# Statistics a step earlier, zero fills issued later, and the token norm's root moved from GpSimd to VectorE

## The chip, the core and the metric

The program runs on one core of a Trainium2 chip. Its engines are TensorE (PE, with its weight loads as PEld), VectorE (DVE), ScalarE (ACT), GpSimd (POOL) and SyncE (SP, which issues DMAs); all transfers run on the core's 16 DMA engines. The metric is the time of one execution in device microseconds. The profile is one execution taken by the hardware profiler; its span runs from the first to the last instruction.

## The reference

One layer on `x` of shape (4, 64, 64, 256), float32:

```python
def _ln_c(v, eps=1e-6): ...          # mean/variance over the 256 channels
x = x + dcnv2(_ln_c(x), ...)         # offsets by a 3x3 convolution (27 outputs),
#   g = base + patch + offset; four corners of xp at floor(g), floor(g)+1, bilinear weights,
#   times sigmoid(mask): bil[b,h,w,k,c] for nine taps k; out = bil.reshape(.., 9*256) @ kernel + bias
t = tokens(x)                        # 16384 tokens of 256
t = t + moe(_ln_t(t, eps=1e-5))      # _moe returns tokens + sum over the top 2 of 8 experts
#   logits = tokens @ router_w.T; weights = top-2 of the softmax, renormalised
#   per expert: (gelu(tokens @ w1[e] + b1[e]) @ w2[e] + b2[e])
x = t.reshape(x.shape)
```

## The kernel before

**Units.** An image has 4096 pixels, 32 tiles of 128. Four tiles (512 pixels) are a block in stage one and a "super" in what follows: 8 per image, 32 in all. The convolution of a super is 18 slots (9 taps times two pairs of tiles), so there are 576 slots, and every engine's program is one loop over slots in which each stage stands at a fixed offset. Slot numbers below are these; a super's own slots are 0 to 17.

**Stage one** (`stage_one` on each engine, four parts per step, so a step is four slots) prepares the blocks: SP loads 512 KB of `x` (`load_block`, L315); DVE takes statistics (L691, L695, L698); POOL raises variance plus eps to the power -0.5 (L435); DVE makes the shift (L703); ACT normalises in place (L521); SP writes the block four times into the table of corner pairs in DRAM (L346); PE turns it (L886), convolves it to offsets (L911, L916), shifts (L894); ACT copies (L509, L515); DVE adds biases (L710). Half an image later DVE turns offsets into corner indices and weights, the plan (`half_math`, L640 to L670), and SP writes it to DRAM (L334). Constants SCALE to OFFS_ADD say how many steps behind its statistics each piece of a block's work stands; A_FIRST steps run ahead of slot 0, the rest one for every four slots, up to about slot 124.

**A slot of the convolution:** POOL issues two indirect gathers of 512 KB (L454) for slot q once DVE has done slot q-5 (ring of ten buffers); ACT scales the first corner (L553) and, behind it in the same slot, copies the turned pair of slot q-2 (L558); DVE adds the other three corners in six instructions (L861, with sums in PSUM from slot 129 on); PE turns the pair one slot later (L1014) and multiplies three slots later (L942, eight per slot). Indices and weights of nine slots come by one plan load (L360), which SP issues at slots 9, 18, 27 and so on, after DVE has finished the slot before.

**Between supers.** At slot 4 of the next super DVE adds the residual (L723), takes statistics (L620, L623) and adds eps (L729, `eps_done`). POOL at its slot 9 waits for that and computes `rstd` by a power (L444); DVE at slot 8 normalises (L827 to L833, waiting for `rstd_done`), PE turns (L956) and makes router logits (L962), DVE at slot 14 picks the top two and sorts each group of tokens. A group is mostly four supers (72 slots). POOL scatters a group's token rows twice each into a sorted buffer in DRAM (`usort`, two of them used in turn; L471), starting 24 slots after the group's last super; SP loads sorted tiles (L419), PE and ACT run the expert (L1004, L1030, L983, L986, L569, L588, L598), SP writes `ysort` (L408), POOL gathers results (L485), DVE combines (L823).

**Zero fills.** The sorted buffers have padding rows, so all 40 pieces of 256 KB (20 of each buffer) are first written with zeros, from a zeroed SBUF tile `xin[:, 2]` (L357). SP issues two at every stage-one step from slot 0, behind that step's table writes and load and ahead of what else stands in the slot, to slot 76. POOL's first scatter and SP's first tile load wait for all 40.

SP's DMA queue is in order: an issue that is held delays those behind it.

## Time and profile before

| what | value |
| --- | --- |
| median of 3 runs | 2541.29 us (2536.61 to 2545.01) |
| the profiled execution | 2538.45 us |
| its span | 2536.6 us |
| PE, DVE, ACT, POOL busy | 91%, 75%, 61%, 68% of the span |
| mean granted TensorE clock | 0.974 of full speed |

The span is 1.85 us short of its execution's own time; the profiled execution is 2.84 us below the median. Busy time of POOL leaves out the steady 0.3 us between two of its DMA issues. In views, a row in square brackets ends with the engine's idle time before the work and with who ended it. "SPq" rows are SP's DMA issues, and their duration is how long the issue held the queue.

### The profile page before, as it was taken

Reading aid. Unit: us, or ns where it says so; the run is one execution under the profiler, and the core shown is the slowest. Engines: PE = TensorE matmul, PEld = TensorE weight load, DVE = VectorE, ACT = ScalarE, POOL = GpSimd, SP = SyncE. Lnnn points to the kernel's source line nnn. Section 1 sums busy time; section 2 is a strip of 40 time slices with the busy share of each in tenths; the row PEclk is TensorE's granted clock in tenths of the full one; section 3 lists DMA queues with packets and bytes.
Section 4 is the critical chain, followed back from the end, with each engine's and each line's share of the span. In section 5 each row is a group of like instructions: output and inputs, shape, how many; then the busy total and the mean of one; then the engine's idle time right before and its main releaser. Section 6 shows DMA issues by size and latency. Waiting matters only on the chain.

```text
span 2536.6 us, 48627 instructions
## 1 busy us (share of the span) xinstructions
PE 2315.0 (91%) x14358; PEld 2073.4 (82%) x14358; DVE 1913.8 (75%) x5552; ACT 1548.6 (61%) x3744; POOL 1718.9 (68%) x1735
## 2 busy tenths in 40 slices
PE   6799998968999999899999999999989998899895
PEld 6788897856888888888888887888888887788795
DVE  4788898868787789778887888777967887676343
ACT  4554554535666676567766676666656765566464
POOL 1665764777557777777777777777777777755545
PEclk9899999989999999999999999999999999999998
DMA  9999999989999999999999999999999998997566
GB/s 313 362 394 396 394 406 366 310 324 349 341 323 353 375 385 367 341 356 396 376 342 355 382 377 347 345 375 378 351 348 359 388 371 299 337 339 232 174 204 181
DMA packets 369424, 869.60 MB, mean 343 GB/s; under 512 B 49160, under 2 KB 178440, under 8 KB 368912
## 3 DMA queue, kind: packets, MB, share of 16 engines
q0 software_dynamic: 190464, 671.20, 71.4%
q1 hardware_dynamic: 177440, 193.70, 22.5%
q8 instruction: 124, 2.03, 0.3%
q10 hardware_dynamic: 1264, 1.59, 0.2%
q14 instruction: 132, 1.08, 0.1%
HBM read 724.43 MB, written 141.90 MB: 342 GB/s over the span
## 4 chain that ended last, share of the span: by engine, by line
PE 35%; DMA 23%; DVE 15%; POOL 12%; issue 7%; ACT 5%; ACTq 1%; SPq 1%; POOLq 0%; DVEq 0%
DMA arena<-corner_table,plan_st 15%; PE psum L942 12%; POOL arena L454 8%; PE psum L1030 7%; PE psum L986 6%; DVE psum L861 5%; DMA xin<-usort 5%; DVE arena L861 5%; PE psum L1014 3%; POOL usort L471 2%; DMA yg<-ysort,pos 2%; PE psum L1004 2%; POOL yg L485 1%; DMA plan_st<-plans 1%; PE psum L911 1%
## 5 line engine op out<-in xcount | busy, mean ns | idle before, releaser
L454 POOL DMA_INDIRECT arena<-corner_table,plan_st x1152 | 1143.2, 992 | 501.6 <-issue 243.4
L942 PE MATMUL psum<-wc_sb,bt 128*128 128x256 f32 x4608 | 1110.7, 384 | 29.9 <-ACT bt L558 29.7
L861 DVE SCALAR_TENSOR_TENSOR psum<-arena,plan_st,psum 128x256 f32<-128x256 f32 x1788 | 742.2, 483 | 305.8 <-ACT psum L553 303.6
L942 PEld LDWEIGHTS psum<-wc_sb,bt 128*128 128x128 f32 x4608 | 850.6, 193 | 130.5 <-ACT bt L558 31.6
L553 ACT ACTIVATE psum<-arena,plan_st 128x256 f32<-128x256 f32 x894 | 400.6, 474 | 239.4 <-DMA arena<-corner_table,plan_st 198.4
L558 ACT ACTIVATE bt<-psum 128x512 f32<-128x512 f32 x576 | 338.8, 588 | 192.8 <-PE psum L1014 191.3
L1014 PE MATMUL psum<-ident,arena 128*128 128x128 f32 x2304 | 355.4, 278 | 90.5 <-DVE arena L861 45.0
L1014 PEld LDWEIGHTS psum<-ident,arena 128*128 128x128 f32 x2304 | 285.6, 143 | 173.0 <-DVE arena L861 66.8
L861 DVE SCALAR_TENSOR_TENSOR arena<-arena,plan_st,psum 128x256 f32<-128x256 f32 x894 | 386.8, 474 | 0.0
L861 DVE SCALAR_TENSOR_TENSOR arena<-arena,plan_st 128x256 f32<-128x256 f32 x774 | 316.5, 478 | 88.4 <-ACT arena L553 87.8
L485 POOL DMA_INDIRECT yg<-ysort,pos x256 | 248.0, 969 | 133.1 <-issue 75.2
L1030 PE MATMUL psum<-tile_buf,wcur 128*128 128x128 f32 x2624 | 329.2, 280 | 2.5 <-ACT tile_buf L598 2.5
L986 PE MATMUL psum<-experts,tile_buf 128*128 x1312 | 331.2, 380 | 0.0
L471 POOL DMA_INDIRECT usort<-arena,pos x256 | 256.8, 1003 | 97.8 <-issue 77.6
L1030 PEld LDWEIGHTS psum<-tile_buf,wcur 128*128 128x128 f32 x2624 | 315.1, 196 | 3.9 <-issue 3.7
L569 ACT ACTIVATE tile_buf<-psum,experts 128x128 f32<-128x128 f32 x656 | 189.0, 379 | 133.5 <-PE psum L1030 133.2
L986 PEld LDWEIGHTS psum<-experts,tile_buf 128*128 128x128 f32 x1312 | 226.4, 190 | 22.4
L553 ACT ACTIVATE arena<-arena,plan_st 128x256 f32<-128x256 f32 x258 | 126.0, 504 | 181.9 <-DMA arena<-corner_table,plan_st 179.4
L588 ACT ACTIVATE wcur<-experts 128x512 f32 x264 | 152.1, 624 | 53.5 <-issue 53.0
L823 DVE SCALAR_TENSOR_TENSOR acc<-yg,tw,acc 128x256 f32<-128x256 f32 x256 | 123.7, 484 | 68.3 <-ACT acc L593 32.9
L983 PE MATMUL psum<-biases,picked 128*128 128x256 f32 x328 | 138.6, 422 | 13.5 <-ACT tile_buf L569 13.4
L598 ACT ACTIVATE tile_buf<-psum 128x512 f32<-128x512 f32 x164 | 96.3, 587 | 46.5 <-PE psum L986 46.3
(108 smaller groups left out, 1917.3 us busy)
## 6 DMA issues: line engine op xcount, KB each, us to landing
xin<-usort SPq DMA_DIRECT2D x164, 256.0 KB
ysort<-tile_buf SPq DMA_DIRECT2D x164, 256.0 KB
arena<-in_x SPq DMA_DIRECT2D x64, 512.0 KB, 11.9
corner_table<-arena SPq DMA_DIRECT2D x128, 256.0 KB, 7.3
arena<-corner_table,plan_st POOLq DMA_INDIRECT x1152, 7.4
out<-acc SPq DMA_DIRECT2D x128, 128.0 KB, 5.4
usort<-xin SPq DMA_DIRECT2D x40, 256.0 KB, 14.7
experts<-in_wblk SPq DMA_DIRECT2D x1, 4108.0 KB, 15.8
```

The source lines that it names most:

```text
L454: pool.indirect_dma_start(ring[r], None, tables[s // BLOCKS], bass.IndirectOffsetOnAxis(ap=plan_st[:, v // HU, CORNERS, v % HU:v % HU + 1] ...
L471: pool.indirect_dma_start(usort[SORT_IN[gi]], bass.IndirectOffsetOnAxis(ap=pos[:, gi % NG, col + kk:col + kk + 1], axis=0), u[s % UR][:, t ...
L485: pool.indirect_dma_start(yg[:, n % NYG, kk, :], None, ysort[gi % NG], bass.IndirectOffsetOnAxis(ap=pos[:, gi % NG, col + kk:col + kk + 1] ...
L553: act.activation(dst, ring[r][:, 0:C], ACT.Copy, scale=plan_st[:, v // HU, 0, v % HU:v % HU + 1]).then_inc(first_corner, 1)
L558: act.activation(bt[:, q % 2, :], psum[:, turn_bank(q), :], ACT.Copy).then_inc(bt_done, 1)
L569: act.activation(hid[:, i % 2, n:n + ROWS].rearrange("p (q a) -> p a q", a=2), psum[:, bank(i, 5), n:n + ROWS].rearrange("p (a q) -> p a q ...
L588: act.activation(wcur[:, i % NW, h, 0:W2_AT], experts[:, bass.ds(first, W2_AT)], ACT.Copy).then_inc(w1_done, 1)
L861: dve.scalar_tensor_tensor(out=dst, in0=ring[(2 * slot + t) % RING][:, q * C:(q + 1) * C], scalar=plan_st[:, v // HU, q, v % HU:v % HU + 1 ...
L942: ins = pe.matmul(psum[:, h, t * C:(t + 1) * C], bt[:, q % 2, n:n + P], wc_sb[:, w:w + C], start=False, stop=k9 == TAPS - 1 and k == KC - ...
L986: ins = pe.matmul(dst, hid[:, i % 2, n:n + P], experts[:, bass.ds(first + W2_AT + k * C, C)], start=False, stop=k == KC - 1, skip_group_ch ...
L1014: ins = pe.transpose(psum[:, turn_bank(q), n:n + P], bil[q % BILS][:, t, k * P:(k + 1) * P], ident[:])
L1030: ins = pe.matmul(psum[:, bank(i, 5), n:n + ROWS].rearrange("p (a q) -> p a q", a=2), wcur[:, i % NW, h, k * C + m * P:k * C + (m + 1) * P ...
```

## The change

1. Stage one. XNORM, TABLE, A_TURN, VERT, V_COPY, SHIFT and OFFS_ADD are one larger, AHEAD one smaller, and thus A_FIRST one larger. Counted in slots, everything from the normalisation on stands where it stood; the statistics of a block, POOL's root and the shift stand four slots earlier, and so does no load. One more step runs ahead of slot 0. The load of the convolution's weights `wc` (2.3 MB, tied to step 4) stands one block earlier in SP's order.
2. Zero fills. Pieces of buffer 0 stand one by one at slots 44 to 91, every 2.5 slots, from the same SBUF tile; pieces of buffer 1 at slots 96 to 162, every 3.5 slots, copied from a zeroed 256 KB piece of DRAM (`zeros`, written once at slot 44). Each buffer has its own semaphore; the first scatter of group 0 and of group 1 wait each for its own 20.
3. The token norm's root. POOL's power and its wait go. DVE computes it at slot 6 of the next super in eleven instructions on 128x4: a shift and a multiply-add on the bits, and three Newton steps of three, each waiting for the one before.

```diff
-SCALE, XNORM, TABLE, A_TURN, VERT, V_COPY, SHIFT, OFFS_ADD = 1, 1, 2, 2, 3, 4, 4, 5
+SCALE, XNORM, TABLE, A_TURN, VERT, V_COPY, SHIFT, OFFS_ADD = 1, 2, 3, 3, 4, 5, 5, 6
-LOADED, AHEAD, PARTS = 5, 3, 4
+LOADED, AHEAD, PARTS = 5, 2, 4
+FILL_FROM, FILL_STEPS = (44, 96), (2.5, 3.5)
-X_LOAD, SUM0, SUM1, POW, NORM, TURN, LOGIT, TOP = -9, -3, 4, 9, 8, 9, 13, 14
+X_LOAD, SUM0, SUM1, ROOT, NORM, TURN, LOGIT, TOP = -9, -3, 4, 6, 8, 9, 13, 14
+NEWTON = 3
...
+            def fill(n, j):
+                src = xin[:, NXIN - 1, :] if n == 0 else zeros.rearrange("(p a) c -> p (a c)", a=2)
+                sp.dma_start(usort[n][j * TILE:(j + 1) * TILE, :].rearrange("(p a) c -> p (a c)", a=2), src).then_inc(s_fill[n], 16)
...
                     if part == 0:
                         stage_one(i)
-                        for j in (2 * (i - A_FIRST), 2 * (i - A_FIRST) + 1):
-                            fill(j)
...
+                if slot in fill_at:
+                    if slot == FILL_FROM[0]:
+                        sp.wait_ge(s_row, 3)
+                        sp.dma_start(zeros.rearrange("(p a) c -> p (a c)", a=2), xin[:, NXIN - 1, :]).then_inc(s_zeros, 16)
+                    if slot == FILL_FROM[1]:
+                        sp.wait_ge(s_zeros, 16)
+                    fill(*fill_at[slot])
...
-                if (s := super_at(slot, POW)) is not None:
-                    pool.wait_ge(eps_done, s + 1)
-                    pool.tensor_tensor(out=rstd[:], in0=veps[:], in1=mhalf[:], op=ALU.pow).then_inc(rstd_done, 1)
...
-                        pool.wait_ge(s_fill, 16 * len(fills))
+                        if gi < 2:
+                            pool.wait_ge(s_fill[gi], 16 * sort_tiles[gi])
...
+            def root(s):
+                dve.wait_ge(eps_done, s + 1)
+                link(dve.tensor_scalar(half_bits[:], veps[:].bitcast(i32), 1, None, ALU.logical_shift_right))
+                link(dve.tensor_scalar(rstd[:].bitcast(i32), half_bits[:], -1.0, float(0x5f3759df), ALU.mult, ALU.add))
+                for _ in range(NEWTON):
+                    link(dve.tensor_tensor(slope[:], rstd[:], rstd[:], ALU.mult))
+                    link(dve.scalar_tensor_tensor(out=slope[:], in0=slope[:], scalar=-0.5, in1=veps[:], op0=ALU.mult, op1=ALU.mult))
+                    link(dve.scalar_tensor_tensor(out=rstd[:], in0=slope[:], scalar=1.5, in1=rstd[:], op0=ALU.add, op1=ALU.mult))
...
+                if (s := super_at(slot, ROOT)) is not None:
+                    root(s)
                 if (s := super_at(slot, NORM)) is not None:
-                    dve.wait_ge(rstd_done, s + 1)
```

SP at slots 36 to 39 before: `corner_table<-arena` are table writes, `arena<-in_x` a block's load, `usort<-xin` zero fills, `plan_st<-plans` the plan load.

```order
L346 DMA corner_table<-arena 64x4x256 x4
L315 DMA arena<-in_x 128x4x256
L357 DMA usort<-xin 128x512 x2
L360 DMA plan_st<-plans 128x90
L346 DMA corner_table<-arena 64x4x256 x4
```

The same place after:

```order
L352 DMA corner_table<-arena 64x4x256 x4
L321 DMA arena<-in_x 128x4x256
L365 DMA plan_st<-plans 128x90
L352 DMA corner_table<-arena 64x4x256 x4
L321 DMA arena<-in_x 128x4x256
```

The two fills between the load and the plan load are gone there.

DVE from slot 41 to 44 before: behind the accumulations (L861) of slots 42 and 43 comes the norm of super 1.

```order
L703 SCALAR_TENSOR_TENSOR tile_buf<-tile_buf 128x4
L710 TENSOR_TENSOR wcur<-psum,tile_buf 128x108
L861 SCALAR_TENSOR_TENSOR arena<-arena,plan_st 128x256 x12
L827 COPY mean<-mv 128x4
L828 TENSOR_TENSOR std<-veps,rstd 128x4
L830 TENSOR_SCALAR arena<-arena,mv,rstd 128x256 x4
```

The same place after (the second and third Newton steps repeat the three rows from L752 on):

```order
L718 TENSOR_TENSOR wcur<-psum,tile_buf 128x108
L749 TENSOR_SCALAR half_bits<-veps 128x4
L750 TENSOR_SCALAR rstd<-half_bits 128x4
L752 TENSOR_TENSOR slope<-rstd 128x4
L753 SCALAR_TENSOR_TENSOR slope<-slope,veps 128x4
L754 SCALAR_TENSOR_TENSOR rstd<-slope,rstd 128x4
```

The root stands ahead of slot 42's six accumulations, two slots ahead of the norm that uses it. On POOL, where group scatters run between gathers, one row goes: before,

```order
L454 DMA arena<-corner_table,plan_st 128x1024 x4
L471 DMA usort<-arena,pos 5120x256 x2
L444 TENSOR_TENSOR rstd<-veps,mhalf 128x4
L454 DMA arena<-corner_table,plan_st 128x1024 x4
L471 DMA usort<-arena,pos 5120x256 x2
```

and after

```order
L461 DMA arena<-corner_table,plan_st 128x1024 x4
L479 DMA usort<-arena,pos 5120x256 x2
L461 DMA arena<-corner_table,plan_st 128x1024 x4
L479 DMA usort<-arena,pos 5120x256 x2
L461 DMA arena<-corner_table,plan_st 128x1024 x4
```

where gathers and scatters follow each other without it. PE's and ACT's orders are the same before and after.

## Rows read from the trace of the kernel before

**Rows 1.** The page: span, part 1, and DMA of part 2 (40 slices).
```profile
span 2536.6 us, 48627 instructions
PE 2315.0 (91%) x14358; PEld 2073.4 (82%) x14358; DVE 1913.8 (75%) x5552; ACT 1548.6 (61%) x3744; POOL 1718.9 (68%) x1735
DMA  9999999989999999999999999999999998997566
```

**Rows 2.** The page, part 4: shares of the chain by engine.
```profile
PE 35%; DMA 23%; DVE 15%; POOL 12%; issue 7%; ACT 5%; ACTq 1%; SPq 1%; POOLq 0%; DVEq 0%
```

**Rows 3.** Windows (supers 2, 4, 6; then a later stretch): stretch, length, busy, clock, DMA.
```profile
218.00:295.00 77.00, 69.29 (x445) 63.03 (x445) 66.51 (x217) 42.63 (x91) 47.09 (x44) 0.96 1.04 388
363.00:445.00 82.00, 70.88 (x448) 63.59 (x446) 71.98 (x235) 41.56 (x90) 44.53 (x43) 0.96 0.99 371
517.00:599.00 82.00, 56.49 (x278) 45.46 (x276) 55.31 (x161) 27.72 (x57) 62.99 (x56) 0.88 0.88 316
1000.00:1500.00 500.00, 475.29 (x2891) 424.55 (x2891) 400.29 (x1125) 329.91 (x811) 377.63 (x391) 0.99 0.99 364
```

**Rows 4.** Timeline, SP's queue at slots 36 and 72: start, time held.
```profile
221.62 9.03 SPq L357 DMA_DIRECT2D usort<-xin  x2
230.69 1.34 SPq L360 DMA_DIRECT2D plan_st<-plans  x1
...
367.52 8.41 SPq L357 DMA_DIRECT2D usort<-xin  x2
375.98 1.50 SPq L360 DMA_DIRECT2D plan_st<-plans  x1
```

**Rows 5.** Timeline, POOL and PE behind those plan loads.
```profile
246.05 1.01 POOL L454 DMA_INDIRECT arena<-corner_table,plan_st  x1 [9.22 <-DVE arena L861]
390.17 1.01 POOL L454 DMA_INDIRECT arena<-corner_table,plan_st  x1 [9.51 <-DMA plan_st<-plans]
258.62 3.78 PE L942 MATMUL psum<-wc_sb,bt 128*128 128x256 f32 x8 [6.28 <-ACT bt L558]
401.40 3.78 PE L942 MATMUL psum<-wc_sb,bt 128*128 128x256 f32 x8 [5.23 <-ACT bt L558]
```

**Rows 6.** Waits of ACT, 80 to 600 us: total, times, longest.
```profile
ACT arena L521 <- DVE tile_buf L703: 32.2, 11, 6.3
```

**Rows 7.** Timeline, end of the stretch ahead of slot 0: DVE, and SP's load.
```profile
47.91 0.64 SPq L315 DMA_DIRECT2D arena<-in_x  x1
55.29 0.27 DVE L710 TENSOR_TENSOR wcur<-psum,tile_buf 128x108 f32<-128x108 f32 x1 [4.15 <-PE psum L894]
```

**Rows 8.** One line's view, L315, the block loads: from issue to landing.
```profile
DMA to landing us min/median/max: 4.1/8.3/28.5
```

**Rows 9.** The page, part 6: a fill's size and time to landing.
```profile
usort<-xin SPq DMA_DIRECT2D x40, 256.0 KB, 14.7
```

**Rows 10.** View of L444, POOL's root: durations, and POOL's idle before it.
```profile
L444 POOL TENSOR_TENSOR rstd<-veps,mhalf x32: 1033/1044/1253, 167.0 to 2344.5; 128x4 f32<-128x4 f32 x32
  DVE veps L729: 21.3, 11
```

**Rows 11.** Timeline, DVE: a small instruction in a chain that waits on itself.
```profile
1267.72 0.18 DVE L790 TENSOR_SCALAR tid<-tef 128x40 int32<-128x40 f32 x1
1267.94 1.66 DVE L861 SCALAR_TENSOR_TENSOR psum<-arena,plan_st,psum 128x256 f32<-128x256 f32 x4
```

**Rows 12.** Timeline: POOL's root between a scatter and a gather, and PE behind it.
```profile
1293.45 1.05 POOL L444 TENSOR_TENSOR rstd<-veps,mhalf 128x4 f32<-128x4 f32 x1
1294.69 1.02 POOL L454 DMA_INDIRECT arena<-corner_table,plan_st  x1 [0.19 <-DVE psum L861]
1303.85 0.63 PE L1014 MATMUL psum<-ident,arena 128*128 128x128 f32 x4 [3.07 <-DVE psum L861]
```

**Rows 13.** Groups by line, 90 to 500 us, then 640 to 2000: count, busy, mean ns.
```profile
L454 POOL DMA_INDIRECT arena<-corner_table,plan_st x200 | 219.8, 1099 | 142.7 <-DVE arena L861 67.7 <-issue 41.4 <-DMA plan_st<-plans 33.2
L454 POOL DMA_INDIRECT arena<-corner_table,plan_st x721 | 690.7, 958 | 256.8 <-issue 151.0 <-DVE arena L861 69.1 <-DVE psum L861 36.8
```

More of the change, by code:

```diff
@@ L60 @@
 TOPS = 2 + 2 * BT + 1
+NEWTON = 3
+ROOT_OPS = 2 + 3 * NEWTON
 def tokens(g):
@@ L183, in metaformer_kernel @@
     usort = [nc.dram_tensor(f"usort{n}", [sort_tiles[n] * TILE, C], fp32, kind="Internal").ap() for n in range(2)]
-    fills = [usort[n][j * TILE:(j + 1) * TILE, :] for n in range(2) for j in range(sort_tiles[n])]
+    zeros = nc.dram_tensor("zeros", [TILE, C], fp32, kind="Internal").ap()
+    fill_at = {FILL_FROM[n] + int(j * FILL_STEPS[n]): (n, j) for n in range(2) for j in range(sort_tiles[n])}
     ysort = [nc.dram_tensor(f"ysort{n}", [tiles(n) * TILE, C], fp32, kind="Internal").ap() for n in range(NG)]
@@ L216, in metaformer_kernel @@
         veps, rstd, mhalf = sb("veps", [P, BT]), sb("rstd", [P, BT]), sb("mhalf", [P, BT])
-        std = sb("std", [P, BT])
+        std, slope, half_bits = sb("std", [P, BT]), sb("slope", [P, BT]), sb("half_bits", [P, BT], i32)
         std1, mean = sb("std1", [P, KEPT, BT]), sb("mean", [P, KEPT, BT])
@@ L266, in metaformer_kernel @@
         plan_out, plan_in = sem("plan_out"), [sem(f"plan_in{h}") for h in range(2)]
-        s_zero, s_border, s_row, s_edge, s_half, s_fill = (
-            sem(n) for n in ("s_zero", "s_border", "s_row", "s_edge", "s_half", "s_fill"))
+        s_zero, s_border, s_row, s_edge, s_half, s_zeros = (
+            sem(n) for n in ("s_zero", "s_border", "s_row", "s_edge", "s_half", "s_zeros"))
+        s_fill = [sem(f"s_fill{n}") for n in range(2)]
         a_x = [sem(f"a_x{r}") for r in range(XR)]
@@ L350, in stage_one @@
                     sp.dma_start(wc_sb[:], wc).then_inc(s_wc, 16)
-            def fill(j):
-                if j < len(fills):
-                    if j == 0:
-                        sp.wait_ge(s_row, 3)
-                    sp.dma_start(fills[j].rearrange("(p a) c -> p (a c)", a=2), xin[:, NXIN - 1, :]).then_inc(s_fill, 16)
+            def fill(n, j):
+                src = xin[:, NXIN - 1, :] if n == 0 else zeros.rearrange("(p a) c -> p (a c)", a=2)
+                sp.dma_start(usort[n][j * TILE:(j + 1) * TILE, :].rearrange("(p a) c -> p (a c)", a=2), src).then_inc(s_fill[n], 16)
             def load_plan(s, h):
@@ L412, in _ @@
                     j = i - FIRST_TILE[gi]
-                    if i == 0:
-                        sp.wait_ge(s_fill, 16 * len(fills))
+                    if j == 0 and gi < 2:
+                        sp.wait_ge(s_fill[gi], 16 * sort_tiles[gi])
                     if j == 0:
@@ L729, in add_residual, with link @@
                     dve.tensor_scalar(veps[:], mv[:, :, 1], 1e-5, None, ALU.add).then_inc(eps_done, 1)
+            def root(s):
+                k = [ROOT_OPS * s]
+                def link(ins):
+                    k[0] += 1
+                    ins.then_inc(rstd_done, 1)
+                    dve.wait_ge(rstd_done, k[0])
+                dve.wait_ge(eps_done, s + 1)
[5 more added lines that the diff above has]
+                    link(dve.scalar_tensor_tensor(out=rstd[:], in0=slope[:], scalar=1.5, in1=rstd[:], op0=ALU.add, op1=ALU.mult))
+                assert k[0] == ROOT_OPS * (s + 1)
             def top_two(s):
```

## The prediction

> **What bounds the kernel now.** I read the page first [rows 1]: PE is busy for 91% of the span, and the DMA engines read 9 tenths or more in nearly every slice until the last supers, so both are close to full together, with DVE (75%) and POOL (68%, without the 0.3 us between its issues) not far behind. The chain of waits [rows 2] says the same in another way: PE holds 35% of it, DMA 23%, DVE 15%, POOL 12% and "issue" 7%, so no engine is the bound throughout. Third, the windows [rows 3], whose columns after the length are busy PE, PEld, DVE, ACT, POOL, then clock, DMA share and GB/s. Four kinds of stretch show. In supers 2 and 4 (77 and 82 us) DVE has 66.5 and 72.0 us of work and PE 69.3 and 70.9, the DMA share is 1.04 and 0.99. In super 6 (517 to 599) PE has only 56.5 us in 82: no expert tiles run yet, the scatters have begun, and POOL has 63 us plus its gaps, so POOL and the gathers set the pace. From 1000 to 1500 us PE is busy for 475 of 500 us. What can be won there is at most the other 25.
>
> **Statistics a step earlier.** Nothing is added or removed; only DVE's three pieces, POOL's root and the order of waits move by four slots. What it takes away: ACT's normalisation (L521) stood only two slots behind the shift that DVE makes for it, and since ACT otherwise runs ahead of DVE, it was held: 32.2 us in 11 waits [rows 6]. With four more slots between them these waits go. Few of them end at PE, as ACT runs ahead for a reason that remains (the ring of gathers). I take a tenth, -3 us, with bounds of 0 and -10 (a third, what would pass if DVE followed ACT each time).
>
> What it may cost: a block's data must have landed four slots (about 15 us) earlier. Ahead of slot 0, the load of block 9 is issued at 47.91 and its statistics now stand before the bias add at 55.29 that the first plan needs [rows 7]. Loads land after 8.3 us in the median [rows 8]: 56.2 by that, while early loads in idle queues take the minimum, 4.1, thus 52. I take 0; the bound is the median plus the 1.9 us of the statistics, +3. The weights' load, 2.3 MB, comes ahead of one more block load; at the DMA rates of [rows 3], some 400 GB/s, it is 6 us, put on a block that has a step of slack: inside the same bound. Later, a load is issued eight slots (30 us) ahead of use where it was twelve; the longest landing of all 32 is 28.5 us [rows 8], so this holds, narrowly, and thinner fills help it.
>
> **The fills.** They are the surest gain. At slot 36 SP was held for 9.03 us by two fills before it could issue a plan load; at slot 72 for 8.41 us [rows 4]. POOL cannot gather slot 45 or 81 without that load: it stood idle 9.22 and 9.51 us, and PE, behind ACT's copies, 6.28 and 5.23 us [rows 5]. (The first of POOL's waits is put down to DVE, which had long been done; the plan load issued at 230.69 is what it waited for.) In the new order no fill stands before slot 44, so the 6.28 us go whole. At slot 72 the two fills become none, with single ones at 69 and 71: I count 4 of the 5.23. Behind a PE stall of this size some us at half the clock follow (mean 0.96 in both windows of [rows 3], where 1000 to 1500 has 0.99): 0.03 of 77 and 82 us is 2.3 and 2.5 us of a full clock's work, of which I take half, 2. Sum: -12. Bounds: -4, if the table writes in the same full queue hold the plan loads just as long, and -18, if other supers gain as well.
>
> The work is not gone: 10.5 MB are written in slots 44 to 162. Half of it falls where POOL and the gathers pace (super 6, DMA 0.88) and where expert tiles begin. 20 pieces at 256 KB in 350 GB/s are 15 us of DMA time in 66 slots (over 250 us), 6%; also, the last piece of buffer 0 is issued at slot 91 and the first scatter stands at POOL's slot 96, which POOL reaches once DVE has done 91. With the median landing of 14.7 us [rows 9] against one or two slots (some 4 to 8 us) and the scatter's place behind that slot's gathers (2.5 us), POOL may wait up to 8 us there. Before, all had long landed. I take +4 for both, with bounds of 0 and +12.
>
> **The token norm's root.** Off POOL: 32 times 1.04 us [rows 10] and 0.2 us to the next issue, 40 us, and up to 21.3 us of idle time in which it waited for the variance. What of it ends on the path: [rows 12] show one place. The root stands at 1293.45 between a scatter and the gathers of slot 315, all queued with no idle time but the 0.3 us; the gathers land late, ACT's copy of slot 313 stands behind them, and PE idles 3.07 us at 1303.85. There 1.24 us come back whole. This is a slot 27 of a group; at others POOL is held by DVE's ring anyway. Over the whole program I take the share of the chain that hangs on when POOL issues: 12% POOL, 7% issue, and of the 23% DMA some 15% gathers, 34% of 40 us: -14. Bounds: -3 and, everything on the path, -40.
>
> On to DVE: eleven linked instructions. The nearest row is a chained one on 40 columns, from 1267.72 to 1267.94, 0.22 us with its wait on itself [rows 11]; with 4 columns I take 0.20. Thus 2.2 us per super, 70 us in all. Behind it in DVE's queue are six accumulations of slot 6, for which PE's transposes and POOL's ring wait. DVE holds 15% of the chain [rows 2]: +11. Bounds: 0 and +70. The norm itself waits for nothing new, since its POOL wait goes.
>
> **The sum.** -3 - 12 + 4 - 14 + 11 = -14 us. The profiled execution's 2538.45 gives 2524.4; it stands 2.84 below the median, so the median should be **2527 us**.
>
> **The rivals.**
> - *DVE becomes the bound.* For: in supers 2 and 4 it has 66.5 and 72.0 us of work, and without the plan stalls these would be some 70 and 75 us long; add 2.2 and little slack is left. Seven early supers and the first super of each of seven groups, where the sort has filled DVE, would pass on all of 2.2: +31. POOL then waits at its ring, so nothing of its 14 comes back, and the late fills cost their +8: 2541.3 - 12 + 31 + 8 - 3 = 2565. It decides where DVE's idle time in the five slots behind the root is under 2.2 us. Against: 1000 to 1500 us has 100 us without DVE work [rows 3]. Chance 0.12.
> - *POOL was the bound.* Its 40 us come back nearly whole, -35, DVE's 70 us hide but for 5: 2541.3 - 3 - 12 + 4 - 35 + 5 = 2500. For: super 6 and rows 12. Against: 12% of the chain. Chance 0.12.
> - *No difference.* PE's 475 us in 500 are the floor, the early plan loads stay late behind table writes (-4), POOL's and DVE's parts cancel (-3 and +3): 2537. For: both queues' full state remains. Chance 0.16.
> - *Late fills collide.* The 12 us of the bound come, at the first scatter and in super 6, where POOL has no reserve: 2527 + 8 = 2535. Chance 0.08.
> - *DVE's small instructions slow POOL's gathers.* While DVE's sums lay in SBUF a gather's issue took 1099 ns, later, with sums in PSUM, 958 ns [rows 13]: 0.14 us lost per gather when DVE reads SBUF twice. Nine instructions of the root read SBUF twice; if each held POOL for 0.15 us, that is 43 us on POOL, what the change took away, and with the same 34% +14: 2541. Chance 0.06.
>
> The Trainium skill (SBUF — State Buffer, the rules on the shared port pair) says that a VectorE instruction with two SBUF inputs and a GpSimd instruction that reads SBUF exclude each other for the whole instruction. Rows 13 fit that in sign; no row shows a small instruction doing it. By that page the last rival's 2541 would be the result, by the chain's shares 2527.
>
> **How the numbers follow.** The forecast has 0.46. A measurement of this kernel can tell about 0.3%, 7.6 us, from no change. Faster than 2533.7 are the forecast and the second rival: 0.58. Within: third, fourth and fifth, 0.30. Slower than 2548.9: the first, 0.12. For the range, the bounds of the terms reach, in the likelier half, from 2500 to some 2550; this takes in all cases but the first: 2500 to 2550.
>
> **What the profile after would show.** Fills: no POOL wait of 9 us at slots 45 and 81, super 2 near 70 us, super 4 near 75. Statistics: L521's waits for L703 gone, the first gather still at 69 to 73 us. POOL: no L444, its waits on the variance gone, PE's stalls at slot 27 of a group about 1.2 us shorter. DVE: 352 more instructions, busy time up by some 65 us, and PE's waits for L861 up by no more than 10. Wrong would be the forecast if PE's waits for DVE grew by more than 20 us, if POOL waited on a fill at its first scatter for over 5 us, or if DVE waited for a block's load in the slots.

## The result, and the profile after

The changed kernel takes 2508.21 us in the median of 4 runs (2506.97 to 2509.99), the kernel before 2540.49 on the same chip (2536.61 to 2545.01): a ratio of 0.9873, 95% interval 0.9855 to 0.9891. That is 32 us less where I had forecast 14. A repeat gave 0.9883 (0.9863 to 0.9903). The direction was right and the time lies in the range; the size was off by 18 us. The point that has to be explained is therefore not whether the steps work, but which of them is worth so much more than I gave it. The kernels of the experiments ran on chips where the kernel before takes 2534 us in the median, so each is given as a ratio to the kernel before on the same chip.

The page of the changed kernel, span and part 1, to be read against [rows 1]:

```profile
span 2505.2 us, 48980 instructions
PE 2304.3 (92%) x14358; PEld 2060.2 (82%) x14358; DVE 1968.9 (79%) x5904; ACT 1549.6 (62%) x3744; POOL 1681.2 (67%) x1703
```

DVE has its 352 further instructions and 55 us more work, POOL its 32 fewer and 38 us less. Part 4 of the same page, the chain of waits, against [rows 2]:

```profile
PE 30%; DVE 28%; DMA 21%; POOL 9%; issue 6%; ACT 4%; SPq 1%; ACTq 1%; DVEq 0%; POOLq 0%
```

DVE's share went from 15% to 28%, which looks like trouble made by the added root. The runs below say that this share is worth very little time: a share of the chain tells who stands on it, not what a microsecond of that engine costs.

The windows of the changed kernel at its supers 2, 4 and 6 and the later stretch, columns as in [rows 3]:

```profile
214.80:282.90 68.10, 66.11 (x442) 60.45 (x442) 66.71 (x226) 42.73 (x92) 43.91 (x41) 1.00 1.04 395
353.00:428.10 75.10, 68.72 (x453) 61.85 (x451) 73.16 (x245) 44.16 (x94) 45.12 (x41) 1.00 1.03 392
499.10:579.40 80.30, 59.49 (x296) 48.98 (x294) 57.98 (x175) 28.53 (x58) 60.06 (x53) 0.85 0.92 343
1000.00:1500.00 500.00, 478.44 (x2928) 425.72 (x2927) 415.64 (x1226) 332.90 (x816) 371.72 (x388) 1.00 1.00 371
```

Super 2 is 68.1 us long where it was 77, super 4 75.1 where it was 82, both with PE at the full clock; DVE is busy for 66.71 of the 68.10 us and has become the limit there. In super 2 the fills are the reason, as forecast; in super 4 they are not by themselves, as the runs below show. SP's queue at slots 36 and 72, start and time held:

```profile
214.85 0.33 SPq L365 DMA_DIRECT2D plan_st<-plans  x1
353.07 3.73 SPq L365 DMA_DIRECT2D plan_st<-plans  x1
```

The plan load of slot 36 no longer stands behind 9.03 us of fills [rows 4] but leaves at once, and the one of slot 72 is held for 3.7 us. POOL at slot 81 then waits for it for 5.22 us, not 9.51 [rows 5], and PE behind it does not stop at all:

```profile
374.69 0.94 POOL L461 DMA_INDIRECT arena<-corner_table,plan_st  x1 [5.22 <-DMA plan_st<-plans]
```

The later fills hold plan loads too, in this execution: the load of slot 81, issued at 390.97, was held for 8.10 us behind a fill held for 5.17, and POOL waited 10.61 us for it at 412.80, with PE's waits behind that under 3 us. In a second execution of the same kernel POOL's only wait for a plan load in 80 to 640 us was 1.3 us.

A first accounting by stretches. I take the end of DVE's last accumulation of slots 89, 143 and 575, thus the supers 0 to 4 (with the prologue), 5 to 7, and 8 to 31, in the one profiled execution of each kernel. Two executions of one kernel differ by some 3 us in such a stretch (the changed kernel twice: 428.1 and 430.5, 216.8 and 213.0, 1649.4 and 1651.3).

| kernel | supers 0-4 | 5-7 | 8-31 |
|---|---|---|---|
| before | 444.1 | 216.5 | 1665.8 |
| changed | 428.1 | 216.8 | 1649.4 |
| difference | -16.0 | +0.3 | -16.4 |

Half of the gain lies in the first five supers, where I had looked for it. The other half comes behind super 7, spread over all of them: 0.7 us per super in the mean, 1.6 to 3.8 us in each four supers. There stage one has ended and only the last six fills (slots 145 to 162) are left, so what remains is the root.

### The profile page after: what moved, and what is told of

The parts are those of the page before. It is cut to its first block, busy times and chain, and to the rows that moved or that the text cites. A ratio compares the mean times of both kernels' runs of the same rounds, so it can differ in the third digit from the quotient of the medians.

```text
span 2505.2 us, 48980 instructions
## 1 busy us (share of the span) xinstructions
PE 2304.3 (92%) x14358; PEld 2060.2 (82%) x14358; DVE 1968.9 (79%) x5904; ACT 1549.6 (62%) x3744; POOL 1681.2 (67%) x1703
## 4 chain that ended last, share of the span: by engine, by line
PE 30%; DVE 28%; DMA 21%; POOL 9%; issue 6%; ACT 4%; SPq 1%; ACTq 1%; DVEq 0%; POOLq 0%
DMA arena<-corner_table,plan_st 15%; PE psum L969 11%; DVE arena L888 10%; DVE psum L888 7%; PE psum L1057 6%; POOL arena L461 6%; PE psum L1013 6%; DMA xin<-usort 5%; PE psum L1041 3%; POOL usort L479 2%; PE psum L1031 1%; DVE acc L849 1%; ACT psum L561 1%; DVE tile_buf L699 1%; PE psum L1010 1%
## 5 line engine op out<-in xcount | busy, mean ns | idle before, releaser
L1057 PE MATMUL psum<-tile_buf,wcur 128*128 128x128 f32 x2624 | 323.3, 277 | 3.1 <-ACT tile_buf L606 3.1
L1057 PEld LDWEIGHTS psum<-tile_buf,wcur 128*128 128x128 f32 x2624 | 309.4, 194 | 4.5 <-issue 4.3
```

What stands on the lines that cost most here:

```text
L1057: ins = pe.matmul(psum[:, bank(i, 5), n:n + ROWS].rearrange("p (a q) -> p a q", a=2), wcur[:, i % NW, h, k * C + m * P:k * C + (m + 1) * P ...
```

## The experiments

### One part alone

Three kernels have one part of the change each. The edit of e_fills is the diff's lines on fill_at, zeros and s_fill; that of e_stats:

```diff
-SCALE, XNORM, TABLE, A_TURN, VERT, V_COPY, SHIFT, OFFS_ADD = 1, 1, 2, 2, 3, 4, 4, 5
+SCALE, XNORM, TABLE, A_TURN, VERT, V_COPY, SHIFT, OFFS_ADD = 1, 2, 3, 3, 4, 5, 5, 6
-LOADED, AHEAD, PARTS = 5, 3, 4
+LOADED, AHEAD, PARTS = 5, 2, 4
```

and e_root has the diff's root(s) on DVE and no power on POOL.

> The kernel before with the later zero fills alone. Theory (the fills held the plan loads): supers 2 and 4 lose their stalls, POOL's waits of 9 us at slots 45 and 81 go, some -16 us to slot 129 and nothing after it, ratio 0.994. Rival (the held ACT was as costly, and the fills gave only the PE stall of 6 us): -6 to -8 us, ratio 0.997.

> The kernel before with stage one's statistics a step earlier alone. Theory (ACT's 32 us of waits end nowhere): -1 to -3 us, within the noise, ratio 0.999; the fills still hold the plan loads. Rival (ACT's waits were on the path of the early supers): -8 to -10 us, ratio 0.9965.

> The kernel before with the token norm's root on DVE alone. Theory (POOL's root and its wait were dearer than the chain's share, DVE's eleven instructions hide): all of the change's gain behind slot 144, -14 us from super 8 to 31, and 0 to -3 in the early supers, together ratio 0.994. Rival (the gain behind slot 144 comes from a shifted alignment that the other two parts make): -3 us or less behind slot 144, ratio 0.999.

Measured, as ratio to before: fills 0.9958 (0.9943 to 0.9973), -11 us; statistics 1.0013 (0.9996 to 1.0029), nothing that can be told; root 0.9959 (0.9941 to 0.9977), -10 us. The fills fall between their theory (0.994) and its rival (0.997). By the stretches super 2 falls from 77.5 to 67.0 us with them alone, and super 4 only from 82.1 to 80.7. The root gained less than its theory had (0.994), but where it had said: supers 8 to 31 take 1648.6 us against 1665.8.

### One part taken back

> The kernel after with the root back on POOL at slot 9. Theory: it keeps the gain to slot 129, some -18 us, and loses that behind it: ratio 0.993. Rival (alignment): it keeps nearly all, ratio 0.988.

> The kernel after with stage one's statistics back at their old place: fills and root alone. Theory (statistics a step earlier give nothing and cost a little): 0.9915, no slower than the kernel after. Rival (the early root on DVE needs ACT unheld, which is where the parts gain together): 2 to 5 us slower than the kernel after, in supers 1 to 6.

> The kernel after with the fills back at two per step from slot 0: statistics and root. Theory: the stalls at slots 45 and 81 are back, 10 to 12 us slower than the kernel after; a block's statistics, four slots earlier, now wait for loads behind the fills (slack to landing was 5 to 10 us for seven blocks in the trace of before), which may cost up to 5 us more. Ratio 0.993 to 0.998.

> The changed kernel once more, beside the others on one chip. If the parts only add up (fills 0.9958, statistics 1.0013, root 0.9959): 0.993. If the 0.9873 of the first measurement holds, the root gives more than twice as much beside the other two as alone, and half-clock time behind 640 us is near 24 us, as in its first profile.

Measured: without the root (u_root, fills and statistics) 0.9959 (0.9942 to 0.9976); without the statistics (u_stats) 0.9923 (0.9900 to 0.9946); without the later fills (u_fills) 0.9938 (0.9916 to 0.9960); the changed kernel again 0.9883. Against the mean of its two ratios, 0.9878, the last part put in is worth 21 us for the root, 15 for the fills and 11 for the statistics. Each of these is uncertain by some 5 to 7 us. So the root is the largest part by the medians, and the one that I had at -3 (-14 on POOL, +11 on DVE). Three expectations missed: u_root was to keep 18 us and kept 10, u_stats was to be no slower than the changed kernel or, by its rival, 2 to 5 us, and is 11 us slower, and in u_fills the long waits for plan loads came back at other places (POOL waits 13.4 us at 140 us and 8.0 at 210, not at slots 45 and 81).

### What the root costs on each engine

no_root is the kernel before without the token norm's root on any engine: the scale is a constant 1, so this part of the computation is left out.

```diff
-                    pool.wait_ge(eps_done, s + 1)
-                    pool.tensor_tensor(out=rstd[:], in0=veps[:], in1=mhalf[:], op=ALU.pow).then_inc(rstd_done, 1)
...
+            dve.memset(rstd[:], 1.0).then_inc(rstd_done, 1)
```

> The kernel before without the root on any engine (rstd is the constant 1, set once; POOL neither waits for the variance nor computes, DVE does not wait). It measures what POOL's part costs by itself. Theory (POOL's 1.24 us delay the gathers at slots 27 of a group, PE then stalls 3 to 5 us and runs at half clock behind it, and DVE's eleven instructions are free): the same as with the root on DVE alone, 0.996, stalls at slots 243, 315, 387 and 459 gone. Rival (DVE's 70 us cost their 15%, 11 us, and POOL's gain is twice the measured one): 0.9915.

Measured 0.9939 (0.9918 to 0.9960), -15 us (-10 to -21), where DVE's root in place of POOL's had given -10; it lies between the theory's 0.996 and the rival's 0.9915. The other half is both_roots: the kernel before, with DVE's eleven instructions added into a scratch tile and POOL's power kept.

> The kernel before with DVE's eleven instructions of the root added at slot 6, their result in scratch; POOL's power stays and is the one used. So this is DVE's cost alone. Theory A: DVE's 2.2 us per super hide behind its idle time almost everywhere, and the supers 0 to 2 pass on some 4 us: ratio 1.000 to 1.003, 2534 to 2541. Theory C (DVE's term was rightly sized, and POOL's gain is larger than it seems): 1.004 to 1.006, +11 to +15.

Measured 1.0022 (1.0008 to 1.0036), +6 us. DVE's timeline in that kernel shows what is added:

```profile
1292.48 0.16 DVE L744 TENSOR_SCALAR half_bits<-veps 128x4 int32<-128x4 int32 x1
...
1294.68 0.16 DVE L749 SCALAR_TENSOR_TENSOR extra<-slope,extra 128x4 f32<-128x4 f32 x1
1294.88 1.66 DVE L884 SCALAR_TENSOR_TENSOR psum<-arena,plan_st,psum 128x256 f32<-128x256 f32 x4
```

From 1292.48 to 1294.88 are 2.4 us per super, 77 us in all; 6 of them reach the end. By the stretches, supers 8 to 31 take 1666.4 us against 1665.8: there DVE's 58 us (24 times 2.4) cost 1 us by these two profiles.

### Is it POOL's work, its wait, or its place?

At this point my theory was that POOL's power at slot 9 made PE stop at slot 27 of each group and that the half clock behind these stops made the price. It had support: PE stood 5.1, 3.1, 2.7 and 4.6 us at slots 243, 315, 387 and 459 in the kernel before and under 2 us in the changed one, and the records of the granted clock sum to 47.8 us at 1.2 GHz in 640 to 2290 us before, and 23.9 after. Three kernels put a power back on POOL, in the changed kernel: with its wait for the variance (a_pow); on a constant tile, without that wait (a_dose); and that one at slot 0 in place of 9 (dose_else). Nothing reads the result in any of them.

```diff
+                if (s := super_at(slot, POW)) is not None:
+                    pool.wait_ge(eps_done, s + 1)
+                    pool.tensor_tensor(out=extra[:], in0=veps[:], in1=mhalf[:], op=ALU.pow).then_inc(extra_done, 1)
```

(with in0=one4[:] and no wait in a_dose; POW = 0 in dose_else). Not shown are the waits on extra_done that keep two writes of the scratch tile, and POOL's reading of the variance, in order.

> The changed kernel, with the POOL power of the kernel before put back at its old place (slot 9 of each super, wait for the variance and all) but into a scratch tile that nobody reads: DVE's root stays. Theory A (what the change won in its third part is POOL's own queue: the power and its wait at slot 9 made PE stall at slot 27 of each group, and half-clock time followed): 2505 + 11 to 20 = 2516 to 2525, PE stalls of 2.5 us or more again at slots 243, 315, 387, 459, and over 34 us of half clock in 640 to 2290 us. Theory B (what was won is that DVE's norm no longer waits for POOL): no more than +3, 2505 to 2508, since here nothing waits for the power.

> The same power on POOL at slot 9, but on a constant tile and without the wait for the variance: the microsecond alone. If the 1.04 us of work in POOL's queue is what costs (theory A1), the time is that of the kernel with wait and power, 2516 to 2525, with the same stalls. If it is the wait for the variance (theory A2; 11 waits of up to 21 us, nearly all in the first seven supers, where POOL would run ahead), it costs at most 3 us: 2505 to 2508, with half-clock time of 17 to 24 us as in the changed kernel.

> The changed kernel with the one power on a constant tile per super at slot 0 of the super in POOL's order, not slot 9. Theory A (a full queue: the place does not matter): as with slot 9, 2523 to 2529. Theory P (it is the place: at slot 9 the power stands between scatters and gathers of slots 27 and 45 of a group, behind which PE stalled): under 2515.

Measured: 0.9966 (0.9953 to 0.9978), 0.9966 (0.9954 to 0.9978), 0.9964 (0.9953 to 0.9976). All three are the same +22 us over the changed kernel. So it is neither the wait, nor DVE's waiting for the result, nor the place: it is 1.04 us of work, and 0.2 us to the next issue, in POOL's queue. And the half clock is not the price either: a_dose has 20.5 us of it in 640 to 2290 us and a_pow 17.1, no more than the changed kernel, and both are slower all the same; dose_else has 34.1 us and takes the same time as these two. The stops did not come back with the power either: at the four slots a_pow and dose_else have none over 2 us. That theory falls.

The next dose has two such powers per super at slot 9.

> The changed kernel with two powers on a constant tile per super on POOL at slot 9 (the run before had one, +21 us). Theory A (from super 8 on POOL's queue is full: in 1000 to 1500 us of the kernel before it is busy for 377.6 us and has 0.3 us behind each of 391 instructions, 495 of 500 us, so its work sets the pace): the second power costs at least what the first did, up to its whole 1.2 to 1.3 us in each of the 24 supers behind super 7, +21 to +31, and little in the supers ahead of it: 2546 to 2557. Theory B (the first power cost what it did by where it met a wait, and that is spent): +0 to +8, 2526 to 2534.

Measured 1.0032 (1.0019 to 1.0045), 2544 us: 17 us more for the second power, under the 21 to 31 that I had expected (the time is 2 us under my lower end), and over twice of what the rival allowed. Its profiled execution took 2552.65 us, 8.6 above the median, so a part of its stretches' length can be its own. The windows of supers 8 to 31 of four kernels (the changed one, with one power, with two, and before) show how the time is made up:

```profile
644.90:2294.30 1649.40, 1569.99 (x9560) 1396.21 (x9559) 1358.38 (x3979) 1089.17 (x2675) 1178.36 (x1227) 0.99 0.98 359
```

```profile
646.10:2313.40 1667.30, 1572.16 (x9560) 1395.61 (x9558) 1358.49 (x3979) 1088.04 (x2675) 1208.72 (x1251) 0.99 0.97 356
```

```profile
657.80:2340.60 1682.80, 1582.92 (x9564) 1406.59 (x9562) 1359.36 (x3978) 1089.22 (x2677) 1228.43 (x1275) 0.98 0.96 352
```

```profile
660.60:2326.40 1665.80, 1578.89 (x9563) 1407.88 (x9561) 1315.84 (x3714) 1089.02 (x2677) 1209.61 (x1251) 0.99 0.97 355
```

The same bytes and matmuls are done in all. In these four the length follows POOL's column and not DVE's: 1208.72 and 1209.61 us of POOL's work go with 1667 and 1666, whether DVE has 1358 or 1316; 1178.36 goes with 1649, 1228.43 with 1683. POOL's waits for DVE in the same windows, of the changed kernel, with one power and with two, show the rest (total, times, longest):

```profile
POOL arena L461 <- DVE arena L888: 121.2, 124, 5.8
```

```profile
POOL arena L467 <- DVE arena L894: 108.4, 122, 3.9
```

```profile
POOL arena L468 <- DVE arena L895: 99.7, 114, 4.9
```

Of the 30 us that one power adds to POOL in these 24 supers (24 times 1.24), 13 are taken from that wait and 18 lengthen the stretch; of the next, 9 and 16 (POOL's busy time grew by 20 us only). POOL thus is not the only bound (that would be 30 of 30), but a microsecond of it costs 0.5 to 0.6 us by these windows.

All stretches, in groups by what POOL has:

| kernel | POOL's power | DVE's root | supers 8-31 |
|---|---|---|---|
| before, e_fills, e_stats, u_root | one | no | 1665.8, 1662.6, 1663.1, 1666.6 |
| both_roots, a_pow, a_dose, dose_else | one | yes | 1666.4, 1665.8, 1667.3, 1664.9 |
| a_dose2 | two | yes | 1682.8 |
| changed twice, e_root, u_stats, u_fills | none | yes | 1649.4, 1651.3, 1648.6, 1650.7, 1652.8 |
| split, newton2, h_split, h_nostats (below) | none here | yes | 1647.4, 1653.1, 1649.9, 1656.7 |
| no_root, a_no_root | none | no | 1644.6, 1639.7 |

Profiled executions lie 8 us under to 9 us over the median of their kernel's runs (no_root 7 and a_no_root 8 under, h_split 6 and a_dose2 9 over), so the table tells groups apart, not single kernels. The eight executions with one power lie within 5 us, whatever else they contain, and all of them some 6 us or more above every one with none. DVE's eleven instructions cost next to nothing while POOL has its power (up to 2 us in the mean of the first two rows), and 4 to 11 once it has not (e_root and the changed kernel less their twins without a root), by these single profiles, of which the two twins are the low ones.

a_no_root, the last row, is the changed kernel with the root left out (scale 1 again); newton2 is a kernel with everything, the experts' load in pieces (below) and two steps of Newton's method in place of three.

> The changed kernel without the root on any engine (the scale is a constant 1, so the output differs): what DVE's eleven instructions still cost in it. If they are hidden as they were while POOL was the bound (+6 us by the kernel with both roots, of which nearly nothing behind super 7): 2502 to 2506. If, with POOL relieved, DVE has become the next bound behind super 7: 2496 to 2501, as the same comparison without the other two edits says (21 us against 17 behind super 7).

> The changed kernel with the experts' load in eight pieces and two steps of Newton's method in place of three, so eight linked instructions in place of eleven, 0.6 us per super less on DVE. By the same reasoning as for the kernel without a root, 3/11 of what that one gains: 0 to 2 us below the kernel in pieces (2503), 2500 to 2504; no measurable gain over the changed kernel is the likelier reading.

Measured 0.9882 (0.9867 to 0.9897), against 0.9873 and 0.9883 for the changed kernel, and 0.9881 (0.9866 to 0.9895), against 0.9878 for the same kernel with three steps (split, below). In the timed runs no gain from a shorter root on DVE can be told, to some 5 us. The 10 us that the profiled execution of a_no_root shows in supers 8 to 31 are for the most part its own: it took 2494.2, the other three runs 2501.8 to 2507.7.

### The stop at slot 111

In every kernel shown so far but newton2 PE stands for 11 to 15 us at slot 111, when the 4.1 MB of experts' weights are loaded at slot 112. The row of the changed kernel, PE's timeline:

```profile
524.30 2.07 PE L969 MATMUL psum<-wc_sb,bt 128*128 128x256 f32 x4 [11.67 <-ACT bt L566]
```

split cuts the load into eight, one each second slot, and lets the three engines that use it wait for all of them:

```diff
-                    sp.dma_start(blocks, wblk).then_inc(s_blocks, 16)
+                if slot in range(BLOCKS_AT, BLOCKS_AT + 2 * NE, 2):
+                    e = (slot - BLOCKS_AT) // 2
+                    sp.dma_start(blocks[:, e * BLKW:(e + 1) * BLKW], wblk[:, e * BLKW:(e + 1) * BLKW]).then_inc(s_blocks, 16)
```

> The changed kernel, with the one 4.1 MB load of the experts' weights at slot 112 cut into eight loads, one each second slot from 112 to 126 (the first expert tile stands at slot 130). Theory: the 12 us in which PE stands at slot 111, in every kernel so far, is the gathers' landing behind that load; in pieces it costs 1 to 4 us instead: 2505 - 8 to - 12, thus 2493 to 2497. Rival: the DMA queues are full here anyway, so the same bytes delay the same gathers, spread over more slots: 2503 to 2507, several stalls of 1 to 3 us in place of the one. Third: the weights land too late for the first tile, over 2507, with PE waiting for them at slot 130.

Measured 0.9878 (0.9862 to 0.9895), 2503.4 us. PE's two longest stops of split in this place:

```profile
515.20 3.78 PE L971 MATMUL psum<-wc_sb,bt 128*128 128x256 f32 x8 [5.21 <-ACT bt L568]
548.24 0.79 PE L966 MATMUL psum<-biases,conv_pick 128*128 128x512 f32 x1 [5.29 <-ACT bt L568]
```

The stop is cut in two, and the time is the changed kernel's within the interval: the rival's 2503 to 2507 was right, though not its stops of 1 to 3 us. That the same bytes hold the same gathers, spread out, is how I read it. A long stop is not a price until something shows that the work behind it was not late anyway.

### What the statistics' step does

The step gains nothing alone (1.0013) or with the fills (0.9959 with it, 0.9958 without), and 11 us as the last of three. My theory was that DVE's root costs in the first seven supers and that early statistics cover it. h_nostats leaves the step out and puts the root of supers 0 to 6 on POOL, where it is not the bound, the others on DVE; h_split is the same on top of split, with the step.

```diff
+                if (s := super_at(slot, POW)) is not None and s < ON_POOL:
+                    pool.wait_ge(eps_done, s + 1)
+                    pool.tensor_tensor(out=rstd[:], in0=veps[:], in1=mhalf[:], op=ALU.pow).then_inc(pow_done, 1)
-                if (s := super_at(slot, ROOT)) is not None:
+                if (s := super_at(slot, ROOT)) is not None and s >= ON_POOL:
```

> The changed kernel without the statistics' step (as in the kernel with fills and root alone: 0.9923 of before, 2514.6), and with the root of supers 0 to 6 on POOL as before, of supers 7 to 31 on DVE. Theory S (DVE's root costs only in the first seven supers, where DVE has no slack, and the statistics a step earlier are worth something only because they hide it): as the changed kernel, 0.988 to 0.989, 2503 to 2507. Rival (the statistics have a worth of their own with POOL relieved): stays at 0.992, 2513 to 2517.

> All three parts, the experts' load in eight pieces, and the root of supers 0 to 6 on POOL, of the others on DVE: each engine has the root where it has slack. If DVE's root still costs in the early supers beside early statistics: 2498 to 2502; if that is already hidden: as the kernel in pieces, 2502 to 2505.

Measured 0.9908 (0.9887 to 0.9929) and 0.9870 (0.9851 to 0.9889). h_nostats is 2513.2, close to the 2514.6 of u_stats and to what the rival had (2513 to 2517); with ratios of 0.9908 and 0.9923 whose intervals overlap, a part of the theory's 10 us can't be excluded. h_split equals split. The root of the early supers on POOL in place of DVE changes the medians by 2 and 4 us, each uncertain by 6 to 8 us, so by the medians it explains a part of the step's 11 at most. The step has a worth of its own beside it: h_split is 10 us (uncertain by 7) faster than h_nostats, and the load in pieces, the other difference of the two, gave nothing. What the traces show of it: in 80 to 600 us ACT waited for DVE's shift in u_stats as it had before [rows 6], and for under 1 us in the changed kernel. ACT's waits, u_stats:

```profile
ACT arena L529 <- DVE tile_buf L711: 38.2, 14, 7.2
```

and the plan load of slot 72, which SP issues, is held longer again in that kernel:

```profile
354.09 9.46 SPq L365 DMA_DIRECT2D plan_st<-plans  x1
```

against 3.73 us above (0.3 in the second execution of the changed kernel). Of the fourteen executions with later fills, four held this load for 9.3 to 9.5 us: the three without the early statistics (e_fills, u_stats, h_nostats) and u_root, which has POOL's root; the ten others held it for 0.3 to 5.7. Super 4 is 80.4 us long in u_stats, 75.1 and 76.5 in the changed kernel. Over all kernels super 4 sorts by this: the nine executions that have the later fills, the early statistics and DVE's root in use from super 0 (with or without dummies on POOL; a_no_root, which needs no root, counted with them) have 74.3 to 78.3 us; of the other eleven ten have 79.4 to 82.1 (h_split 80.9, with POOL's root in this super), and both_roots has 77.2. So some 4 us in one super go with all three, but for both_roots. That the plan load meets a queue with room explains it in all but h_split, which held the load for 4.05 us only and has a long super 4 all the same, so it is an argument and not shown. The sum of the parts taken alone is 18 us (11, 0 or -3, 10), all three give 31. Each of these ratios is uncertain by some 4 us, the excess of 13 by some 9; 4 of it have a place, the rest stays open.

## Why the prediction was right or wrong

**What bounds it: read, and not followed.** I wrote that POOL is busy for 68%, "without the 0.3 us between its issues", and left it at that. The rows were there. In 1000 to 1500 us of the kernel before POOL works for 377.63 us [rows 3], and this is its idle time in the same window (total, times, longest):

```profile
POOL arena L454 <- issue: 57.0, 189, 0.3
POOL usort L471 <- issue: 19.5, 64, 0.3
POOL yg L485 <- issue: 15.6, 51, 0.3
POOL arena L454 <- DVE psum L861: 14.0, 47, 0.3
POOL arena L454 <- DVE arena L861: 12.8, 30, 1.7
POOL rstd L444 <- DVE veps L729: 4.3, 2, 2.4
```

All entries of at most 0.3 us are the step from one issue to the next. What is left in which POOL really waited is 17.1 us of 500: it was occupied for 97% of the time. (Over all of supers 8 to 31 the same count leaves waits of some 119 us in 1665.8, thus 93%.) PE, which I took for the floor with 475.29 of 500, had 95%. The rate by stretch, of starts following starts, would have told me what the busy share hid. The Trainium skill (Perfetto Trace Analysis, GPSIMD Engine Instruction) advises to time this engine by the spacing from start to start and not by the reported duration; the rows agree. POOL's timeline of the kernel before, just ahead of its 5.1 us stop of PE at 1034 us, has 0.94 to 1.05 us of duration and 1.24 to 1.33 from start to start, with no real wait:

```profile
1022.11 1.05 POOL L444 TENSOR_TENSOR rstd<-veps,mhalf 128x4 f32<-128x4 f32 x1
1023.35 1.02 POOL L454 DMA_INDIRECT arena<-corner_table,plan_st  x1 [0.19 <-issue]
1024.68 0.96 POOL L454 DMA_INDIRECT arena<-corner_table,plan_st  x1 [0.30 <-issue]
1025.94 0.98 POOL L454 DMA_INDIRECT arena<-corner_table,plan_st  x1 [0.30 <-issue]
```

**The root, -14 on POOL and +11 on DVE: the step that failed.** I had -3 for it and measured -10 alone and -21 as the last part. Both terms were an engine's work times its share of the chain of waits, and both shares were wrong in the changed kernel. On POOL the cost per root was right: 1.04 us and 0.2, 40 us in all. Taken off the kernel before, it is worth 15 us (no_root) or 16 (both_roots against e_root), which is my 14 within the noise. In the changed kernel it is worth 22 (the three doses; 55% and not 34%) or 20 (u_root against a_no_root), and a second one 17 (42%). The step from 15 or 16 to 22 is itself uncertain by 5. So of the 18 us between -3 and -21 some 8 are this term, and the rest is DVE's, below.

The share fails as a price, not only in the stretch that I took it from. In the kernel before, the chain from 660.6 to 2326.4 us has 14.7% of gathers, 12.5% of POOL and 7.1% of issue, again 34%, and in the stretch ahead of it 41%; the price of POOL's power was 14 to 18 of 30 us in the later stretch and 2 to 5 of 10 in the earlier, by the profiles of the kernels with one dose. DVE has 14% of the chain there, and 58 us added to it cost 1. My second rival, POOL as a bound with 35 us back, had the mechanism, and too high a rate; its time of 2500 is 8 under the result, mine 19 over.

**DVE's root, +11: the other half of that step.** 2.4 us per super against my 2.2 (DVE's busy time grew by 55 us where I had said 65), so its size was right, but 15% of it was no price. By the timed pairs it costs 6 us (2 to 9, both_roots) and 2 (a_pow against u_root) where POOL keeps its power, and 5 (e_root against no_root) and -1 (the changed kernel against a_no_root) without it, the last three uncertain by some 5 to 7. The slack that the first rival's condition asks for is there: DVE waited in 640 to 2290 us for the first corner that ACT scales, that is, for gathers; before, and in the changed kernel:

```profile
DVE psum L861 <- ACT psum L553: 298.7, 203, 4.6
```

```profile
DVE psum L888 <- ACT psum L561: 237.4, 177, 5.6
```

61 us went from this wait; I read them as the root's work and the shorter time (DVE's busy time in supers 8 to 31 grew by 43 us, and they are 16 shorter). PE's waits for DVE, which I had allowed to grow by 10 us, fell; in the same window, before and after:

```profile
PE psum L1014 <- DVE psum L861: 44.2, 25, 5.1
```

```profile
PE psum L1041 <- DVE psum L888: 21.4, 17, 5.2
```

Gathers that came late reach PE through ACT and DVE, and DVE is then the engine named; that is how I read the fall, beside the dose.

**The fills, -12 and +4: right in size.** -11 alone, -15 as the last part. The 6.28 us stop at slot 45 is gone, super 2 is 68.1 where I had said near 70, super 4 75.1 where I had said near 75, with both windows at the full clock. But the 4 us that I had for slot 72 are not the fills' alone: in e_fills the plan load there was held for 9.32 us and super 4 took 80.7, and only with all three parts it is near 75, so that number came true in part by luck. The kernels with later fills take 427 to 434 us for supers 0 to 4, those without 442 to 445. Of the +4 nothing can be seen: supers 5 to 7 took 217.1 in e_fills against 216.5, and POOL waited for no fill at its first scatter, though it did wait 10.61 us for a plan load behind one, as said above.

**The statistics, -3: open.** As a part alone, +3 with an interval that holds zero. ACT's 32 us of waits [rows 6] went as said, the first gather was issued at 70.8 us, inside my 69 to 73, and all of DVE's waits for a block's load (30.2 us, 8 times; before 11.0, 5 times) lie ahead of slot 0. That it gives 11 us as the last of three was not foreseen and is not explained.

**The sum.** I added the parts as if each had the price that it has in the kernel before. Alone they sum to 18 us, with my forecast of 14 close by luck in part: the root gave 7 more than I had, the statistics nothing. Together they give 31. The 13 us between, uncertain by 9, are the part of the miss whose cause stays open. The range was a choice, not a sum: the bounds of my terms add up to 2473 and 2619 us.

**The stops at slot 27 of a group** I had said would be 1.2 us shorter. They went from 3 to 5 us to under 2 us at four of five places; they return in u_root (4.6, 5.1 and 3.8 us at three of these), only in part with a dose (3.2 and 2.6 at two), at all four with two (3.1 to 3.9), and not in both_roots, which keeps POOL's power and is no faster for it. They are a sign of POOL's lateness, not its price.

**DVE's small instructions slow POOL's gathers: no.** This was the last rival. In 640 to 2000 us of both_roots, with nine more instructions of DVE per super that read SBUF twice, one gather takes 956 ns in the mean, before 958 [rows 13]:

```profile
L457 POOL DMA_INDIRECT arena<-corner_table,plan_st x720 | 688.6, 956 | 258.4 <-issue 151.4 <-DVE arena L884 71.1 <-DVE psum L884 36.0
```

The 43 us of that rival would have had to appear as 37 ns per gather. By the Trainium skill (SBUF — State Buffer, Who interferes with whom) a VectorE instruction with both inputs in SBUF and a GpSimd instruction that reads SBUF hold each other out. No run here shows it for instructions of 4 columns beside gathers.

## What to carry over

Ask of each engine how long it is occupied in a stretch, its busy time plus the short fixed gaps between its issues, and count only the waits longer than that gap as slack; a 68% busy engine can set the pace. The share of an engine in the chain is no exchange rate: adding one dummy instruction, and then two, to the engine gives that rate directly and costs one run each. When an engine is relieved by x, expect the time to fall only until the next one is met (here 0.4 to 0.55 of x), and the same relief may be worth more once other parts are in (here 15 or 16 us, and 20 to 22, for the same 40). A stop that can be seen, even of 12 us, is worth nothing until something shows that what stands behind it was not late anyway.

## What the runs showed that I had not expected

Two edits change little but when a DMA is issued: the fills, moved away from SP's plan loads (half of them also copied from DRAM), gave 11 us; the experts' load, cut up over the slots behind its old place, nothing. SP's plan load of slot 72 was held for 3.7 and 0.3 us in two executions of the same changed kernel, and for 9.5 in kernels that differ from it in one part. And PE's half-clock time was no guide to the total: 17 to 20 us of it in 640 to 2290 us in kernels that differ by 20 us, 47.8 and 23.9 in before and both_roots, whose lengths in supers 8 to 31 are equal to 1 us, and 47.8 again in a_dose2, which is the longest.
